# Adapter kernel: one tile number per load on TensorE, two jobs of adapters 5 and 6 moved, and a scatter in place of four stores

### What is the reference?

```python
def reference(x, codebook, ids, w0, scale_log, lora_A, lora_B, w1):   # x (64, 32, 512), ids (64,) in 0..15
    delta = lora_B @ lora_A * 0.5
    n = (w0 + delta).reshape(512, 4, 128) / exp(scale_log)
    q = cb[searchsorted(thresholds(cb), n)]                            # cb: codebook scaled to a largest size of 1
    w_eff = ((q - n) + n) * exp(scale_log) + delta
    x = x + x @ w_eff.T                                                # layer 0: one weight for all 64 batches
    return x + einsum("bsi,boi->bso", x, w1[ids])                      # layer 1: 16 adapters of 512 x 512, one per batch
```

### What was edited?

TensorE loads the adapter number of each tile by itself, just ahead of the tile's waits, instead of four numbers at the head of each round of the loop. The diagonal of adapter 6 and the low part of adapter 5 stand behind the tiles of adapter 2 instead of those of adapter 1. Tile 22, the last but one, is scattered by GpSimd like those before it, and SyncE no longer stores it in four pieces; SyncE and ScalarE still store two batches each of tile 23.

```diff
--- before.py
+++ after.py
@@ -63,8 +63,8 @@
 
 
 
-EYE_AFTER = {1: 6, 3: 7, **{a: a + 4 for a in range(4, NA - 4)}}
-LOW_AFTER = {1: 5, 4: 6, 6: 7, **{a: a + 1 for a in range(7, NA - 1)}}
+EYE_AFTER = {2: 6, 3: 7, **{a: a + 4 for a in range(4, NA - 4)}}
+LOW_AFTER = {2: 5, 4: 6, 6: 7, **{a: a + 1 for a in range(7, NA - 1)}}
 assert sorted(EYE_AFTER.values()) == list(range(MADE, NA)) and sorted(LOW_AFTER.values()) == list(range(MADE - 1, NA))
 
 
@@ -377,17 +377,12 @@
 
             sp.wait_ge(row_ready, 1)
             tiles_n = count_tiles(sp)
-            places = [place(sp, tiles_n - 2, j) for j in range(TB)]
             last_places = [place(sp, tiles_n - 1, j) for j in range(TB // 2)]
-            at = nc.snap((tiles_n + (YB - 2)) % YB, engines=[sp.engine])
             last_at = nc.snap((tiles_n + (YB - 1)) % YB, engines=[sp.engine])
-            sp.wait_ge(y_ready, tiles_n + (YB - 1))
-            for j in range(TB):
-                store_place(sp, *places[j], bass.ds(at, 1), j).then_inc(last_stored, 16)
             sp.wait_ge(y_ready, tiles_n + YB)
             for j in range(TB // 2):
                 store_place(sp, *last_places[j], bass.ds(last_at, 1), j).then_inc(last_stored, 16)
-            sp.wait_ge(last_stored, 16 * TB + 8 * TB)
+            sp.wait_ge(last_stored, 8 * TB)
             sp.sem_inc(all_stored, 1)
 
         @block.gpsimd
@@ -516,7 +511,7 @@
 
             store(0, 0)
             store(1, 1)
-            later_n = pool.value_load(tiles_i[0:1, 1:2], min_val=B // TB - 4, max_val=MAX_TILES - 4)
+            later_n = pool.value_load(tiles_i[0:1, 1:2], min_val=B // TB - 3, max_val=MAX_TILES - 3)
             quads_n = later_n // YB
             with pool.Fori(0, quads_n) as i:
                 for h in (2, 3, 0, 1):
@@ -632,7 +627,7 @@
             act.wait_ge(ends_ps_ready, 1)
             activation(end_i[:, :], end_row_ps, ACT.Copy, bias=1.0)
             activation(tiles_i[:, 0:1], end_row_ps[:, NA - 1:NA], ACT.Copy)
-            activation(tiles_i[:, 1:2], end_row_ps[:, NA - 1:NA], ACT.Copy, bias=-4.0)
+            activation(tiles_i[:, 1:2], end_row_ps[:, NA - 1:NA], ACT.Copy, bias=-3.0)
             activation(off_i[:, :], off_row_ps, ACT.Copy, scale=float(S), bias=float(OFF_BIAS))
             activation(end_col[:, :], end_col_ps, ACT.Copy).then_inc(ends_ready, 1)
             act.wait_ge(rank_ready, 1)
@@ -1019,10 +1014,10 @@
             tiles_n = count_tiles(pe)
 
             def some_tiles(i, begin, n):
-                of_tiles = nc.values_load_multi_w_load_instructions(
-                    tile_i[0:1, bass.ds(TILE_BUFS * i + begin, n)], engines=[pe.engine], min_val=0, max_val=NA - 1)[1]
-                for h, a in enumerate(of_tiles, begin):
+                for h in range(begin, begin + n):
                     t = TILE_BUFS * i + h
+
+                    a = pe.value_load(tile_i[0:1, bass.ds(t, 1)], min_val=0, max_val=NA - 1)
                     pe.wait_ge(tile_ready, t + 1)
                     pe.wait_ge(w_ready, a + 1)
                     pe.wait_ge(y_ready, t + 1)
```

### What does the profiler show before the change?

How to read it: one execution, slowest core, us unless ns; L and a number is a source line. 1 busy time by engine, 2 the same in 40 slices (tenths; PEclk the granted TensorE clock), 3 DMA queues, 4 the chain that set the end, 5 groups by cost and what they waited for, 6 DMA issues and landing times.

```text
span 145.5 us, 2863 instructions
## 1 busy us (share of the span) xinstructions
PE 124.3 (85%) x530; PEld 99.6 (68%) x531; DVE 115.9 (80%) x164; ACT 88.6 (61%) x147; POOL 76.3 (52%) x85
## 2 busy tenths in 40 slices
PE   0189654967999999999999799996999999999990
PEld 0179553645778788777787567774888888888860
DVE  0786998997999897988669548798989999899800
ACT  2179669898954995883834712999128177682121
POOL 6969799999989950000000523335146553755820
PEclk9999999999999999999999999999999999999999
DMA  0839979534299900029936798799929411120133
GB/s 9 204 113 316 300 214 199 171 105 124 73 327 423 396 11 0 5 59 365 385 90 254 266 372 332 247 381 331 401 108 309 160 74 54 70 77 23 72 121 80
DMA packets 12893, 27.72 MB, mean 190 GB/s; under 512 B 2544, under 2 KB 8688, under 8 KB 10832
## 3 DMA queue, kind: packets, MB, share of 16 engines
q10 hardware_dynamic: 2304, 13.96, 27.0%
q1 hardware_dynamic: 8240, 8.25, 17.7%
q0 software_dynamic: 2336, 5.38, 11.0%
HBM read 23.38 MB, written 6.03 MB: 202 GB/s over the span
## 4 chain that ended last, share of the span: by engine, by line
PE 61%; POOL 17%; issue 10%; ACT 4%; DVE 3%; DVEq 3%; POOLq 1%; ACTq 0%
PE ps L1033 40%; PE ps L978 14%; POOL pairs L293 6%; PE ps_w L978 6%; POOL raw L303 4%; ACT pairs L597 3%; POOL pairs L466 1%; DVEq L927 1%; DVE raw L289 1%; DVE tile_parts L904 1%; DVEq L926 1%; POOL x L440 1%; DVE tile_parts L906 1%; POOLq L296 1%; ACT w_sb L603 0%
## 5 line engine op out<-in xcount | busy, mean ns | idle before, releaser
L1033 PE MATMUL ps<-pairs,tile_parts 128*128 x276 | 64.2, 392 | 2.7 <-ACT w_sb L603 1.2
L1033 PEld LDWEIGHTS ps<-pairs,tile_parts 128*128 128x128 f32 x276 | 51.4, 188 | 15.4 <-issue 4.9
L508 POOL DMA_INDIRECT result<-w_sb,row_now x21 | 28.4, 1354 | 56.5 <-issue 29.6
L978 PE MATMUL ps<-pairs,tile_parts 128*128 128x512 f32 x144 | 37.7, 422 | 5.4 <-ACT tile_parts L578 3.0
L293 DVE TENSOR_TENSOR pairs<-raw,pairs 128x2048 fp32r<-128x2048 f32 x16 | 36.5, 2287 | 1.8 <-ACT pairs L597 1.8
L978 PEld LDWEIGHTS ps<-pairs,tile_parts 128*128 128x128 f32 x144 | 28.4, 200 | 13.9 <-POOL pairs L293 3.2
L603 ACT ACTIVATE w_sb<-ps x23 | 13.8, 599 | 30.3 <-PE ps L1033 26.7
L597 ACT ACTIVATE pairs<-raw 128x2048 fp32r<-128x2048 f32 x16 | 30.7, 1921 | 1.1 <-DVE raw L289 0.6
L816 DVE COPY_PREDICATED q<-x,ps_v 128x512 f32<-128x512 uint16 x32 | 23.7, 742 | 2.9 <-POOL q L461 1.1
L906 DVE TENSOR_TENSOR tile_parts<-x,tile_parts (+1 forms) x23 | 15.9, 693 | 3.4 <-DVE tile_parts L904 2.5
L293 POOL TENSOR_TENSOR pairs<-raw,pairs 128x2048 fp32r<-128x2048 f32 x4 | 18.4, 4593 | 0.2
(11 more groups left out here) (138 smaller groups left out, 92.8 us busy)
## 6 DMA issues: line engine op xcount, KB each, us to landing
raw<-w_t ACTq DMA_DIRECT2D x12, 1024.0 KB, 5.5
raw<-w_t SPq DMA_DIRECT2D x4, 1024.0 KB, 8.8
raw<-x_t SPq DMA_DIRECT2D x48, 64.0 KB, 2.5
raw<-x_t POOLq DMA_DIRECT2D x16, 64.0 KB, 3.9
w_sb<-w ACTq DMA_DIRECT2D x1, 768.0 KB, 5.2
raw<-scales POOLq DMA_DIRECT2D x1, 512.0 KB, 5.6
result<-w_sb SPq DMA_DIRECT2D x6, 64.0 KB
result<-w_sb,row_now POOLq DMA_INDIRECT x21, 4.2
```

The lines of the kernel that those rows point to most:

```text
L508: g.indirect_dma_start(rows, bass.IndirectOffsetOnAxis(row_now[:, h:h + 1], 0), y[:, h, :], None, bounds_check=B * S - 1, oob_is_err=False ...
L978: last = mm(bank(m, c), w[:, m, k * P:(k + 1) * P], cols[:, :, k, :], start=(first and i == 0 and k == 0), stop=(last_piece and i == 2 and ...
L1033: last = mm(ps_y[:, h, :], xs[:, h, k * P:(k + 1) * P], pairs[:, bass.ds(at + (low + k * D), D)], start=(n == 0 and k == 0), stop=(n == 2 ...
```

### How long did it take before?

| what | value |
|---|---|
| median of 3 runs | 148.65 us (147.36 to 148.96) |
| profiled execution | 147.38 us, span 145.5 us |
| TensorE busy | 124.3 us (85%) |
| VectorE busy | 115.9 us (80%) |
| ScalarE busy, GpSimd busy | 88.6 us (61%), 76.3 us (52%) |
| chain that ended last | PE 61%, of it the matmuls of layer 1 (L1033) 40% |
| stretch from 100 to 138 us | TensorE busy 37.85 of 38.00 us, VectorE 35.22 us |
| a GpSimd scatter (L508), issue to landing | least 2.8, median 4.2, most 7.0 us |

### What was expected?

The prediction took layer 1 to be bound by TensorE and, close behind it, by VectorE. Its terms summed to minus 0.3 us to plus 0.2 us; it forecast 148.4 us, with a range of 147.2 to 149.3 us.

### What happened to the run time?

The kernel now needs 0.72% more time.

The changed kernel takes 149.82 us (median of 20 runs, 148.0 to 150.38), the kernel before 148.47 us (20 runs, 147.28 to 149.37). The ratio is 1.0072, with a 95% interval of 1.0042 to 1.0102: a small but clear loss, where a gain of 0.25 us had been forecast. The ratio is taken over the fast executions of each kernel alone, so it is not the quotient of the two medians, 1.0091.

What follows compares the result with a forecast made beforehand.

Steps and rivals of the forecast that it cites:

- the tail: Program end: tile 22's scatter issues near 140.5 us, lands near 144.7, beside tile 23's stores, which close the 145.5 us span.
- The route to slower: Program end: tile 22's scatter lands after 7.0 us, at 147.5, kernel about 150.7 us; slower by over 1%: chance 0.11.
- The moved jobs: Start of layer 1: tile 3 loses most of its 1.01 us wait, tile 4 waits instead; 0.2 to 0.3 us left.
- The loads: Loop heads in layer 1: at most 0.5 us off, from the 0.49 us stall before 87.65; no new cost per tile.
- Neither gain reaches the end: Layer 1, VectorE: tile 7's parts stay at 92.79 us, last tile at 138.01; at best a third of a us stays.

### Why was the prediction wrong?

The forecast was 148.4 us, a shade faster than 148.65, with a range of 147.2 to 149.3 us. The changed kernel took 149.82 us against 148.47 for the kernel before, ratio 1.0072 (1.0042 to 1.0102).

**The main cause.** Giving tile 22, the last but one, to GpSimd makes GpSimd finish later, and GpSimd's closing DRAIN, 3.2 us long, then ends after everything else. Before, GpSimd issued its last scatter (tile 21) at 137.98 us, drained from 141.3 to 144.5 us, and SyncE was done at 145.3 us: a slack of 0.8 us. Now the last scatter is issued at 140.33 us, 2.35 us later, the drain runs from 143.5 to 146.8 us, and the span ends at 147.0 instead of 145.5 us. 2.35 us of delay less 0.8 us of slack gives about 1.5 us; SyncE's closing wait grew by 1.4 us (from 0.2 to 1.6). Four runs bear it out: the scatter alone, on top of the kernel before, took 1.0104 of its time (1.0043 to 1.0165); with the scatter put back to SyncE and the rest of the change kept the ratio was 0.9988 (0.9944 to 1.0031); with all scatters on GpSimd but the wait for their landing given to SyncE, so that the drain begins 2.4 us sooner after the last issue, it was 1.0002 (0.9956 to 1.0048); and with nothing moved, but GpSimd's end held until all stores were done, it was 1.0213 (1.0139 to 1.0286), a drain of 3.18 us laid bare. The tail of one trace against the other shows somewhat more than the times do (1.35 us behind the last row copy, against a ratio of 1.0072, or 1.1 us). The loads and the moved jobs may give back the rest, as the 0.9988 allows, but no run shows it clear of noise.

**The step that failed: "the tail".** The prediction said that tile 22's scatter would issue near 140.5 us, land near 144.7 us, and be covered by tile 23's stores, which close the span. The issue was right (140.33 us) and the landing even came sooner (2.6 us after the issue, about 142.9 us). What failed is the last link: the sum ended at the landing, as if the program ended when its last data land. The row that was missing was in the trace of before: GpSimd's DRAIN of 3180 ns at 141.3 us, on the line of the block's end. With it the sum had been: the forecast issue at 140.5 us, plus the 3.3 us that lay between the last issue and the drain before (137.98 to 141.3), plus 3.2 us of drain, is 147.0 us, and 0.2 us of barrier behind it: 147.2 us, where the span measured 147.0. The list of busy times does not show the DRAIN, and neither does the chain that ended last: in both kernels its last piece is ScalarE's row copy, in the changed kernel too, where the span goes on for 4.45 us behind it.

**The route to slower.** It was seen in the right place, a late end of GpSimd's last scatter, but by another mechanism (a landing 7.0 us after the issue, 150.7 us in all). Tile 22's scatter landed after 2.6 us. The longest landing of the changed kernel, 9.0 us, was that of a scatter issued before 95 us; ScalarE's eviction of tile 8 waited 0.94 us for GpSimd around then, and nothing of that wait is left at the end.

**The moved jobs.** The prediction had tile 3 start with most of its wait gone, the wait return ahead of tile 4, and 0.2 to 0.3 us be left. The first two were so: tiles 1 to 3 run through, and the idle time of 1.01 us ahead of tile 3 became 0.96 us ahead of tile 4. But almost nothing was left: tile 4's eviction began 12.74 us after the start of layer 1, 12.76 us before.

**The loads.** For each tile's number loaded by itself, the prediction took at most 0.5 us off the head of the loop's second round and no cost for a load per tile. The 0.49 us stall ahead of tile 5 is gone, and the head of the third round, which had been read as free, gave a little too: tile 9 started 0.64 us behind its parts before (99.51 to 100.15) and 0.44 us behind them now. And from tile 9 to tile 22 no tile pays for its load: evictions follow each other by 2.72 us, as before. Small waits for issue showed ahead of tile 8 (0.16 us) and tile 23 (0.20 us).

**Neither gain reaches the end.** The prediction said that VectorE would hand over its tiles when it did before. This held at the end, with one link off: tile 7's parts, said to stay at 92.79 us, came at 92.49 us; what let VectorE go earlier there was not taken apart. By tile 22 the evictions were 0.22 us ahead of before, counted from the start of layer 1 (63.90 us against 64.12). But VectorE, busy 35.22 of the 38.00 us from 100 to 138 us in both kernels, handed over the last tile 63.42 us after that start in both (138.19 and 138.01 us), the weight loads of that tile followed 0.5 us behind it, and at its eviction the lead was 0.03 us (67.09 against 67.12).

The Trainium skill, "VectorE: DVE Perf Modes", section "The DRAIN you can't avoid", tells of a second kind of DRAIN, from the preamble and postamble of a program, of about 12 ns and constant on all five engines. The DRAINs at the end of this kernel's block come near that on SyncE and ScalarE (13 ns) but took 555 ns on VectorE, 2.1 us on TensorE and 3180 to 3519 ns on GpSimd; for them the measurement decides. The Trainium skill's "Perfetto Trace Analysis", section "DMA Instruction — SWDGE (GPSIMD)", says that the profiled end of such a DMA is the end of writing its descriptors and not of the transfer; the trace agrees: the scatter of tile 22 shows 0.98 us of GpSimd and a landing 2.6 us after the issue.

### What carries over to other kernels?

Ask of each engine when it is through, closing DRAIN included, and not only when the last data land: where two engines share the final stores, the one with the long close should stop first. Here GpSimd had 0.8 us to spare, and one more scatter took 2.35. If the work must stay on GpSimd, let an engine with a short close wait for its landing; here that alone gave the time back (1.0002 of before).

### What did the runs show of the hardware?

GpSimd's closing DRAIN took 3180 ns in all three traces with 21 scatters, whether the last of them was issued 3.3 us or 7.2 us before it; 3262 ns in two traces with 22 scatters; and 3519 ns in the third, where the last of them was still under way. It was no wait for scatters under way, since it took 3180 ns with none; what it does instead was not taken apart.

The granted clock of TensorE differs between executions of one kernel. In the profiled execution of the scatter alone it was 0.50 (1.2 GHz, the lower of its two levels) from 34 to 37 us, after TensorE had been busy for 0.57 of the 3 us from 31 to 34 us. In that of the kernel before it was 1.00 (2.4 GHz) throughout, after 0.64 us of work in the same 3 us. Layer 1 then began at 76.13 us, 74.59 before. In the 23 executions of the kernel before that were taken with the experiments, the mean over the span was 0.996 to 1.000 in ten, which took 147.03 to 148.29 us, and 0.986 to 0.988 in thirteen, which took 148.45 to 149.62 us. That spread is as large as the effect studied, which is why the ends were read against the last row copy. It is not the effect itself: of the changed kernel's executions, the five at 0.993 and above have a median of 148.62 us, against 147.56 us for those ten, and the fifteen below it 149.88 us, against 148.88 us for those thirteen. At a like clock the change costs 1.0 to 1.1 us.
